# P turned in blocks by VectorE and put in order through DRAM in a Flamingo block on one core

## The edit

- The four tiles of P stay in PSUM (the bank ps_tp), where the exponentials are written. VectorE normalises them there and turns them in blocks of 32x32 with one instruction into SBUF. One DMA stores this 128x512 tile to DRAM, and four DMAs load it back with the blocks in order, in rows of 512 bytes. ScalarE and VectorE split it into high and low parts, now one unit later in their order. TensorE no longer turns P.
- The squares of Q are summed by ScalarE, in four instructions with an accumulator, in place of one instruction and a reduction on VectorE.
- TensorE turns Q of the unit before first in every unit, where it came behind the projection of Q in half of them.
- SyncE's loads are grouped by unit: store P, one weight piece, load P, the other pieces.
- Steps of the router and the first feed-forward tiles are placed elsewhere in the order.

```diff
+        qhat_all = part(GRP)
         qT = part(GRP).rearrange("p (b g s) -> p b g s", b=NB, g=GRP)
-        qhat = part(GRP).rearrange("p (g d) -> p g d", g=GRP)
-        prob = part(GRP).rearrange("p (r k) -> p r k", r=GRP)
+
+        pT = part(GRP)
+
+        p_blocks = part(GRP)
...
+        by_tile_ = lambda t: t[:, :, :].rearrange("p b (h i c) -> p (b h) i c", h=2, i=4)
+        pT_view = pT.rearrange("p (i r c) -> p r i c", i=4, r=GRP)
...
+        prob = ps_tp[:, :].rearrange("p (r k) -> p r k", r=GRP)
...
+            def put_p(turned, half):
+
+                sp.wait_ge(p_turn, turned)
+                sp.dma_start(p_dram[half], p_blocks).then_inc(p_out, 16)
+
+            def get_p(turned, half):
+
+                sp.wait_ge(p_out, turned * 16)
+                sp.wait_ge(pTlo_set, turned)
+                for j in range(4):
+                    src = p_dram[half].rearrange("(i k) (j x) -> j k i x", i=4, j=4)
+                    sp.dma_start(pT[j * 32:(j + 1) * 32, :].rearrange("k (i x) -> k i x", i=4), src[j]).then_inc(p_in, 16)
+
+            def unit_loads(it, s):
+
+                coming = [(it, j) for j in pieces_of(it, s + 1)] if s < UNITS - 1 else [(it + 1, j) for j in pieces_of(it + 1, 0)]
+                if isinstance(it, int) and (it == 0 and s == 0 or it == NIT - 1 and s == UNITS - 1):
+                    coming = []
+                if since(it, s, 2):
+                    turned = it * UNITS + s - 1 if isinstance(it, int) else sp.snap(it * UNITS + (s - 1))
+                    put_p(turned, s % 2)
+                for where, j in coming[:1]:
+                    load_piece(where, j)
+                if since(it, s, 2):
+                    get_p(turned, s % 2)
+                for where, j in coming[1:]:
+                    load_piece(where, j)
...
                 act_e.wait_ge(q_done, i + 1)
-                wait(act_e, q_sum, i)
-                nc.scalar.activation(sq_all, q_bank[s], ACT.Square).then_inc(q_sq, 1)
+                wait(act_e, tq_done, i)
+                for g in range(GRP):
+                    last = nc.scalar.activation(qhat[:, g, :], q_bank[s][:, g * HD:(g + 1) * HD], ACT.Square,
+                                                accum_out=ssq[:, 0, g:g + 1])
+                last.then_inc(q_sq, 1)
 
             def p_high(m):
-                act_e.wait_ge(tp_done, m + 1)
-                nc.scalar.activation(pT_hi[:, :, :].rearrange("p b r -> p (b r)"), ps_tp[:, :], ACT.Copy).then_inc(pThi_set, 1)
+                act_e.wait_ge(p_in, 64 * (m + 1))
+                wait(act_e, o_done, m)
+                nc.scalar.activation(by_tile_(pT_hi), pT_view, ACT.Copy).then_inc(pThi_set, 1)
...
-                    if 1 <= s <= 4:
+                    if since(it, s, 1):
                         q_turned(i - 1)
-                        q_part(i, s)
-                    else:
-                        q_part(i, s)
-                        if since(it, s, 1):
-                            q_turned(i - 1)
+                    q_part(i, s)
+                    if since(it, s, 3):
+                        p_high(i - 3)
                     if start and s in (1, 2):
                         first_turned(s + 1, 0)
+                    if isinstance(it, int) and it == NIT - 2 and s == 3:
...
-                    if since(it, s, 2):
-                        p_high(i - 2)
...
             def sum_q(i):
                 dve.wait_ge(q_sq, i + 1)
-                V.tensor_reduce(ssq[:, 0, :], sq[:, :, :], AX.X, ALU.add).then_inc(q_sum, 1)
-                dve.wait_ge(q_sum, i + 1)
                 V.tensor_scalar(ssq[:, 1, :], ssq[:, 0, :], RMS_EPS * HD, None, ALU.add).then_inc(q_eps, 1)
...
             def p_low(m):
                 dve.wait_ge(pThi_set, m + 1)
-                V.tensor_tensor(pT_lo[:, :, :].rearrange("p b r -> p (b r)"), ps_tp[:, :],
-                                as_fp32(pT_hi[:, :, :]).rearrange("p b r -> p (b r)"), ALU.subtract).then_inc(pTlo_set, 1)
+                V.tensor_tensor(by_tile_(pT_lo), pT_view, as_fp32(by_tile_(pT_hi)), ALU.subtract).then_inc(pTlo_set, 1)
...
-                V.tensor_tensor(prob[:, :, :], prob[:, :, :], rinv[:, :].unsqueeze(2).to_broadcast([P, GRP, HD]),
-                                ALU.mult).then_inc(p_set, 1)
+                V.tensor_tensor(prob, prob, rinv[:, :].unsqueeze(2).to_broadcast([P, GRP, HD]), ALU.mult).then_inc(p_set, 1)
+
+            def turn_p(m):
+
+                dve.wait_ge(p_set, m + 1)
+                wait(dve, p_out, 16 * m)
+                V.transpose(p_blocks.rearrange("p (j r c) -> p j r c", j=4, r=GRP),
+                            ps_tp[:, :].rearrange("p (r j k) -> p j r k", r=GRP, j=4)).then_inc(p_turn, 1)
...
+            def router_scores(k):
+                G = homes[k]
+                rt, r3 = G["rt"], G["r3"]
+                dve.wait_ge(r_exp, k + 1)
+                link(V.tensor_reduce(rt[5], r3[2], AX.X, ALU.add))
+                link(V.reciprocal(rt[6], rt[5]))
+                link(V.tensor_tensor(r3[5], r3[2], bc(rt[6]), ALU.mult))
...
                     if since(it, s, 2):
                         normalise(i - 2)
+                        turn_p(i - 2)
...
                     sum_q(i)
+                    if since(it, s, 3):
+                        p_low(i - 3)
...
                     if since(it, s, 3):
                         o_low(i - 3)
-                    if since(it, s, 2):
-                        p_low(i - 2)
...
-            def turn_p(m):
-                pe.wait_ge(p_set, m + 1)
-                wait(pe, pTlo_set, m)
-                for r in range(GRP):
-                    last = nc.tensor.transpose(ps_tp[:, r * P:(r + 1) * P], prob[:, r, :], ident)
-                last.then_inc(tp_done, 1)
-
             def weigh_v(m, s):
-                pe.wait_ge(pTlo_set, m + 1)
+                pe.wait_ge(pTlo_set, m + 2)
...
             def scores(m, s):
                 pe.wait_ge(qT_set, m + 1)
-                wait(pe, p_set, m)
+                wait(pe, exp_set, m)
...
-                    if 1 <= s <= CELLS:
-                        turned_before()
-                        project_q(i, s, par)
-                    else:
-                        if s == 5:
-                            pe.wait_ge(vlo_set, it * CELLS + CELLS)
-                            pe.wait_ge(k_set, it * CELLS + CELLS)
-                        elif since(it, s, 2):
-                            pe.wait_ge(q_set, i - 1)
-                        project_q(i, s, par, first_chunk if start and s == 0 else None)
-                        turned_before()
+                    turned_before()
+                    if s == 5:
+                        pe.wait_ge(vlo_set, it * CELLS + CELLS)
+                        pe.wait_ge(k_set, it * CELLS + CELLS)
+                    project_q(i, s, par, first_chunk if start and s == 0 else None)
...
-                    if since(it, s, 2):
-                        turn_p(i - 2)
```

More of the change, by code:

```diff
@@ L40, with flamingo_block @@
     ROWS += _n
-def flamingo_block(nc, x, ctx_rows, g_xattn, g_ffn, wq, wk, wv, wo, qnw, knw, gate_w, gate_b, w1, b1, w2, b2, consts, x2_dram, out):
+def flamingo_block(nc, x, ctx_rows, g_xattn, g_ffn, wq, wk, wv, wo, qnw, knw, gate_w, gate_b, w1, b1, w2, b2, consts, x2_dram, p_dram, out):
     fp32, f32r, i32 = mybir.dt.float32, mybir.dt.float32r, mybir.dt.int32
@@ L126, in flamingo_block @@
         xt = [y_free[:, k * ROW:(k + 1) * ROW] for k in range(3)] + [work[:, at_qT:at_qT + ROW]]
-        hx = [khat_all, sq_all]
-        t1 = [xn, prob.rearrange("p r k -> p (r k)")]
+        hx = [khat_all, qhat_all]
+        t1 = [xn, p_blocks]
         f_one, f_two = ([kT_all[:, (2 * k + j) * D:(2 * k + j + 1) * D] for k in range(2)] for j in range(2))
@@ L207, in flamingo_block @@
         y_next, x2_out = sem("y_next"), sem("x2_out")
-        q_done, kv_done, tq_done, tk_done, s_done, tp_done, o_done, y_done = (sem(n) for n in (
-            "q_done", "kv_done", "q_transposed", "k_transposed", "scores_done", "p_transposed", "o_done", "y_done"))
-        q_sq, q_sum, q_eps, q_pow, q_set = (sem(n) for n in ("q_squared", "q_summed", "q_eps", "q_rsqrt", "qhat_set"))
+        q_done, kv_done, tq_done, tk_done, s_done, o_done, y_done = (sem(n) for n in (
+            "q_done", "kv_done", "q_transposed", "k_transposed", "scores_done", "o_done", "y_done"))
+        q_sq, q_eps, q_pow, q_set = (sem(n) for n in ("q_squared", "q_eps", "q_rsqrt", "qhat_set"))
         k_sq, k_eps, k_pow, k_set = (sem(n) for n in ("k_squared", "k_eps", "k_rsqrt", "khat_set"))
         vhi_set, vlo_set, qT_set, kT_set = (sem(n) for n in ("v_hi_set", "v_lo_set", "qT_set", "kT_set"))
-        max_set, exp_set, inv_set, p_set = (sem(n) for n in ("max_set", "exp_set", "inv_set", "p_set"))
+        max_set, exp_set, inv_set, p_set, p_turn, p_out, p_in = (sem(n) for n in (
+            "max_set", "exp_set", "inv_set", "p_set", "p_blocks_turned", "p_out", "pT_in"))
```

(110 more changed lines are left out.)

16 lines of the change are left out of this document (6 added, 10 removed).

## The program it belongs to

```python
q = rms_norm((layernorm(x) @ Wq)...)            # 32 heads
k = rms_norm((concat(context, latents) @ Wk)...) # 8 heads, 128 keys a batch
v = (concat(context, latents) @ Wv)...
probs = softmax(einsum("bhgqd,bhkd->bhgqk", q, k) / sqrt(128))
out = einsum("bhgqk,bhkd->bhgqd", probs, v)
x = x + tanh(g_xattn) * (out @ Wo)
x = x + tanh(g_ffn) * ffn(layernorm(x))          # 2 of 3 experts by a softmax router
```

## Where the time went without the edit

| | before |
|---|---|
| time, median of 3 runs | 1688.79 us |
| profiled execution, its own time | 1688.89 us |
| span of the profiled execution | 1686.5 us |
| TensorE busy | 1656.7 us, 98% |
| VectorE busy | 1071.8 us, 64% |
| ScalarE busy | 869.6 us, 52% |
| GpSimd busy | 645.2 us, 38% |
| DMA queue of the loads | 118.38 MB, 23.2% of 16 engines |
| mean granted TensorE clock | 0.995 |
| the chain that ended last | TensorE 89%, VectorE 5% |

### One profiled run, no edit

How to read it: one execution, slowest core, us unless ns; L and a number is a source line. 1 busy time by engine, 2 the same in 40 slices (tenths; PEclk the granted TensorE clock), 3 DMA queues, 4 the chain that set the end, 5 groups by cost and what they waited for, 6 DMA issues and landing times.

```text
span 1686.5 us, 28554 instructions
## 1 busy us (share of the span) xinstructions
PE 1656.7 (98%) x8908; PEld 1408.9 (84%) x8908; DVE 1071.8 (64%) x2203; ACT 869.6 (52%) x2647; POOL 645.2 (38%) x603
## 2 busy tenths in 40 slices
PE   6999999999999999999999999999999999999998
PEld 5888888888888888888888888888878888788886
DVE  5665566565657566666666666666655676697764
ACT  4655545454645454555545554645454555644443
POOL 3443534353534343443444353435352545400000
PEclk9999999999999999999999999999999999999999
DMA  3321212121312122231312130313131223411111
GB/s 127 124 97 44 87 40 85 44 94 45 109 53 81 45 75 62 63 100 51 99 52 85 44 93 30 108 39 112 37 96 41 80 66 94 138 45 39 47 44 32
DMA packets 75819, 119.92 MB, mean 71 GB/s; under 512 B 10464, under 2 KB 27104, under 8 KB 75744
## 3 DMA queue, kind: packets, MB, share of 16 engines
q1 hardware_dynamic: 74736, 118.38, 23.2%
q10 hardware_dynamic: 1008, 0.59, 0.1%
HBM read 109.97 MB, written 8.98 MB: 71 GB/s over the span
## 4 chain that ended last, share of the span: by engine, by line
PE 89%; DVE 5%; ACT 2%; POOL 1%; issue 1%; DMA 1%; SPq 0%; DVEq 0%; ACTq 0%
PE ps_kv L1310 9%; PE ps_kv L1312 9%; PE ps_kv L1311 9%; PE ps_y L1311 6%; PE ps_y L1312 6%; PE ps_y L1310 6%; PE ps_s L1369 6%; PE ps_q L1310 6%; PE ps_q L1312 6%; PE ps_q L1311 6%; PE ps_tq L1324 3%; PE ps_tp L1351 3%; PE ps_o L1312 3%; PE ps_o L1310 3%; PE ps_o L1311 3%; PE ps_kv L1338 2%
## 5 line engine op out<-in xcount | busy, mean ns | idle before, releaser
L540 POOL TENSOR_TENSOR w_lo<-raw,w_hi 128x512 fp32r<-128x512 f32 x316 | 402.8, 1300 | 0.7 <-ACT w_hi L608 0.7
L535 POOL TENSOR_TENSOR ssq<-ssq,half 128x4 f32<-128x4 f32 x128 | 128.9, 1007 | 650.6 <-DVE ssq L833 650.6
L645 ACT ACTIVATE work<-ps_s,nmax 128x128 f32<-128x128 f32 x512 | 180.9, 366 | 281.3 <-DVE nmax L871 281.3
L1310 PE MATMUL ps_kv<-w_hi,kvt_hi 128*128 128x512 f32 x640 | 259.2, 405 | 0.3 <-DVE work L853 0.3
L1312 PE MATMUL ps_kv<-w_hi,kvt_lo 128*128 128x512 f32 x640 | 251.4, 393 | 0.0
L1311 PE MATMUL ps_kv<-w_lo,kvt_hi 128*128 128x512 f32 x640 | 250.3, 391 | 0.0
L1310 PE MATMUL ps_y<-w_hi,parts 128*128 128x512 f32 x512 | 210.1, 410 | 0.6 <-DVE parts L848 0.6
L1312 PE MATMUL ps_y<-w_hi,parts 128*128 128x512 f32 x512 | 203.5, 397 | 0.0
L1311 PE MATMUL ps_y<-w_lo,parts 128*128 128x512 f32 x512 | 203.3, 397 | 0.0
L637 ACT ACTIVATE work<-ps_kv 128x128 f32<-128x128 f32 x256 | 67.1, 276 | 225.3 <-PE ps_kv L1312 225.2
L608 ACT ACTIVATE w_hi<-raw 128x512 fp32r<-128x512 f32 x316 | 180.2, 645 | 4.1 <-DMA raw<-in_L_xattn_Wo 2.7
(11 more groups left out here) (333 smaller groups left out, 3599.4 us busy)
## 6 DMA issues: line engine op xcount, KB each, us to landing
raw<-in_L_xattn_Wq SPq DMA_DIRECT2D x128, 256.0 KB, 3.0
raw<-in_L_xattn_Wo SPq DMA_DIRECT2D x128, 256.0 KB, 2.7
raw<-in_L_xattn_Wk SPq DMA_DIRECT2D x30, 256.0 KB, 2.8
raw<-in_L_xattn_Wv SPq DMA_DIRECT2D x30, 256.0 KB, 2.8
raw<-in_L_ffn_w SPq DMA_DIRECT2D x24, 256.0 KB, 2.8
x_scratch<-y SPq DMA_DIRECT2D x4, 1024.0 KB, 6.0
y<-x_scratch SPq DMA_DIRECT2D x28, 130.0 KB, 2.6
out<-y SPq DMA_DIRECT2D x28, 128.0 KB, 2.3
```

Source lines behind the costliest of these rows:

```text
L535: pow_ = lambda out, a, n: nc.gpsimd.tensor_tensor(out, a, half[:, 0:n], ALU.pow)
L540: nc.gpsimd.tensor_tensor(piece_home(w_lo, it, j), raw_piece(it, j), as_fp32(piece_home(w_hi, it, j)), ALU.subtract).then_inc(w_lo_set, 1)
L645: last = nc.scalar.activation(prob[:, r, :], ps_s[:, r * HD:(r + 1) * HD], ACT.Exp, bias=nmax[:, r:r + 1], accum_out=rsum[:, r:r + 1])
L1310: mm(out, a_hi_, b_hi_, start=k == 0, stop=False)
```

## Forecast, written ahead of the run

The prediction took TensorE, busy in 98% of the span, to set the time: removing the transposes saves 128 x 0.43 = 55 us, giving 1634 us; late units and unevenness add 10, giving 1644 us, range 1630 to 1682 us.

## Measured

Run time went down by 0.75%.

The changed kernel took 1675.28 us, the median of 4 runs (1674.22 to 1677.9), beside 1688.27 us for the kernel before: a ratio of 0.9925, 95% interval 0.9909 to 0.9941. It is faster by about 13 us. The forecast was 1644 us, with a range of 1630 to 1682 us: the time lies in the range, but only 13 of the 44 us that were forecast came.

What follows compares the result with a forecast made beforehand.

Steps and rivals of the forecast that it cites:

- The saving: On TensorE, removing the four transposes of P shortens each of 128 units by 0.43 us, 55 us in all.
- late units and unevenness: Half of 64 short units late by 0.3 us, plus some unevenness at start and end, cost about 10 us.
- The step of the forecast that failed: TensorE, busy in 98% of the span, sets the time; an instruction taken off it shortens the span if its replacement is never late.
- VectorE gets a turn and loses a sum of the same size: no change: On VectorE, a turn of 128x512 is added and the equally large sum of squares, 0.69 us, goes: no change.
- The danger: P's latency through DRAM: ready at 815.2, wanted at about 814 in short units, late by nothing to half a microsecond.
- The mis-sized term: In the product of P with V, half of 64 short units wait 0.3 us, within the 10 us added.
- The granted clock: TensorE's clock was granted in full throughout the kernel before and was expected to stay so.
- all long waits at the start: TensorE's longest waits are a few microseconds at the start; the stretch shown has no gap.

## Afterwards

### Why the forecast had the right side and the wrong size

**The saving was read rightly.** The step that a unit loses 0.43 us, the distance between starts of matmuls and not their busy time, held: where nothing else limits, an iteration of 8 units went from 88.9 to 85.4 us, 0.44 us a unit. That is about 55 us over 128 units. The forecast took off 10 us for late units and unevenness, which left 44 us. The measured gain is 13 us (1688.27 to 1675.28).

**The main cause of the missing part: a second chain became the limit.** In the short units of the ten iterations in which VectorE also works for the router, the chain row maximum, exponentials (ScalarE), normalising, turn, router's dot, epsilon, power (GpSimd), scaling of Q, two further steps and the next row maximum takes 8.15 us, while TensorE without the transposes needs 7.6. TensorE waited there in all 40 short units for the low part of P, and these units became 30 us longer than they are without the router's work. With the router's vectors cut to 16 columns the kernel took 1650.08 us, 25 us less, and these units fell to 7.6 or 7.7 us. With the one row of 0.69 us put back that sums the squares on VectorE, it took 1720.77 us, slower than the kernel before.

**The step of the forecast that failed** was that TensorE alone sets the time of a unit, so that what is taken off it shortens the span, with VectorE put down as "VectorE gets a turn and loses a sum of the same size: no change". As a count of busy time this is right (1071.8 to 1076.1 us). But it asked whether VectorE's work grows, and not how long its chain is beside the shortened unit of TensorE: 8.15 us beside 7.6. The kernel before already had the answer. Here is its VectorE in a router's unit:

```profile
786.42 0.68 DVE L871 TENSOR_REDUCE nmax<-ps_s 128x4 f32<-128x512 f32 x1
...
792.28 0.69 DVE L838 TENSOR_TENSOR work<-ps_kv,ssq 128x512 f32<-128x512 f32 x1 [1.12 <-POOL ssq L535]
...
794.09 0.68 DVE L843 TENSOR_TENSOR parts<-ps_tp,parts 128x512 fp32r<-128x512 f32 x1
794.68 0.68 DVE L871 TENSOR_REDUCE nmax<-ps_s 128x4 f32<-128x512 f32 x1
```

From row maximum to row maximum it is 8.26 us, already more than the 8.05 us of TensorE's unit. The row maximum began 3.02, 3.14, 3.36, 3.59 and 3.83 us behind the start of its scores in five units in a row of such an iteration (iteration 8), and 1.77 us behind in the next, when the long units had begun. This lag cost nothing, because P was split early: the low part of one P was done at 803.0 and wanted by TensorE only at 806.3. The change took this slack away: without the router's work the split ends 0.2 us before the product with V starts (iteration 2: 14.28 and 14.50 us behind the start of the scores), so every tenth by which the chain is too long reaches TensorE.

**The danger was named, but its mechanism was wrong.** The forecast put 10 us on P coming back late from DRAM in half of the short units. P was back: its store landed after 2.0 us (2.7 estimated) and its loads after 1.9 (2.6 estimated), 1.3 us or more before ScalarE split it in every short unit with router's work, and ScalarE sat idle for P only once in 128 units. P waited for its place behind the squares of Q, which in turn wait for the chain. With one load in place of four, so that P was back 0.5 us sooner, the kernel took 1672.51 us, and the waits in the router's units stayed as they were. The mis-sized term: the late units were not half of 64 by 0.3 us, but 40: unit 4 of ten iterations by 1.45 us and the other three by 0.53 us, 3.0 us an iteration, 30 us in all.

**The chain had a contribution that no count of VectorE's work shows.** GpSimd's power takes 1.01 us in every unit of the kernel before. In the kernel after it takes 1.38 us or a little more in 101 of 128 units, all the router's short units among them. In those VectorE's low split of P, which now reads both operands from SBUF (P came from PSUM before), had begun before the power, 0.17 us in the short units, and the power ended 0.87 us behind the end of the split. Overlap alone does not do it. In 23 other units the split began 0.15 to 0.29 us behind the power, and the power took 1.01 us, as here in iteration 2 (GpSimd, then VectorE):

```profile
251.69 1.01 POOL L576 TENSOR_TENSOR ssq<-ssq,half 128x4 f32<-128x4 f32 x1 [2.42 <-DVE ssq L875]
251.96 0.69 DVE L885 TENSOR_TENSOR parts<-work,parts 128x512 fp32r<-128x512 f32 x1 [0.35 <-ACT parts L667]
```

So the router's dot product costs the chain twice: its own 0.75 us, and 0.37 us because it moves the power behind the start of the split; with the router's vectors cut to 16 columns and the split whole, the power of units 5 to 7 was 1.01 us again. With that split cut to 16 of 512 columns inside the loops the power was 1.01 us again and the kernel took 1659.0 us, 16 us less, of which 11 us are the power in units 5 to 7 and 5 us the shorter split itself in unit 4. The Trainium skill, page "SBUF — State Buffer", section "SBUF: two separate sides", says that VectorE and GpSimd share one pair of ports, an "exclusive lock" that a VectorE operation with two SBUF inputs also takes against a GpSimd operation that reads SBUF, and that the one that starts first has it for its whole instruction while the other blocks. Where VectorE starts first the trace agrees: the power's end follows the split's. Where GpSimd starts first it does not: the split was not held up by the power, and took its usual 0.69 us beside it.

**The rest, smaller.** The last iteration lost 3.2 us against before, where 3.5 should have been gained: SyncE issues the loads of the first feed-forward rows before the store of P, and the store, long ready, is issued only behind them, as the queue's timeline of the kernel after shows:

```profile
1400.58 7.19 SPq L473 DMA_DIRECT2D y<-x_scratch  x6
1407.82 0.59 SPq L433 DMA_DIRECT2D p_scratch<-work  x1
```

Here alone ScalarE sat idle for P, for reasons of the queue, and TensorE waited 3.7 us. The granted clock, which the forecast expected to stay in full, was 0.50 (the 1.2 GHz level) from 1413.6 to 1420.4 us, and the matmuls behind the wait started 0.21 us apart where they were 0.12 before. The stretch behind the last scores is 3.0 us longer. In it TensorE waited once more for the low part of P, 2.5 us, and the clock was 0.50 again for 3.4 us. Iteration 0 gained nothing where about 3 us were due; why was not tried. On the other side the router's steps, which the forecast left out, gave something. In the kernel before TensorE waited 3.7 us in the first unit of iteration 14, and the clock was 0.50 from 1262.8 to 1269.6 us; the forecast overlooked both when it put all long waits at the start and the clock in full throughout. In the changed kernel this unit takes 13.13 us in place of 20.60, 7 us less beyond the transposes. With the steps back in their old places it takes 18.97 us, but unit 4 of the same iteration 1.9 us less, and the kernel took 1677.75 us, 2.4 us more, an amount that the intervals do not separate from nothing.

**The account.** Of the 55 us that the transposes were worth, the router's short units took back 30, the last iteration 7, the start and the stretch behind the last scores together 7, and other units of iterations 1 and 12 to 14 about 5; the first unit of iteration 14 added 7. That gives 13 us, as measured.

What stays open: whether an order on ScalarE and VectorE that splits P sooner would restore the slack. It was not tried, so how much of the 30 us the lost slack alone accounts for is argued from the traces and not shown.

### What to carry to other kernels

When the busiest engine gives up work, first measure the cycle of each other engine from one operation to the same operation a unit later, with the idle times that end in other engines; the saving counts only down to the longest of these cycles, and a share of busy time (64% here) does not show it. Look at the stretch with the most side work, and at a lag that grows from unit to unit: it shows a chain that is already too long and lives on slack. A route with more steps uses up that slack even when each transfer is in time, so moving the result out of PSUM or through DRAM has a price in order and in ports as well as in latency. Where VectorE and GpSimd run side by side, look at which of the two starts first before looking at how long they overlap.

### What the runs showed of the hardware

- GpSimd's power of 128x4 elements takes 1.01 us alone. When VectorE's 128x512 subtraction of two SBUF operands (0.69 us) had begun 0.17 us before it, it took 1.38 us; with the router's dot product (0.86 us, also two SBUF operands) begun up to 0.17 us before it, 1.58 to 1.65 us. In the kernel after and the six runs made from it, it ended 0.86 to 0.88 us behind such a 128x512 operation that had begun first.
- The other way round nothing was lost: with the subtraction begun 0.15 to 0.29 us behind the power, both kept their times, 0.69 and 1.01 us.
- VectorE turned 128x512 float32 values from PSUM in blocks of 32x32 in 0.72 us, the same as its other operations of that size (0.67 to 0.70 us).
- A store of 256 KB landed 2.0 us from its issue, a load of 64 KB in rows of 512 bytes 1.9 us, a load of 256 KB in rows of 2 KB 2.8 us. Each of the small loads held the queue for about 0.47 us, so four of them landed 3.3 us from the first issue, only 0.5 us behind one large load.
- The granted TensorE clock fell to 0.50 (1.2 GHz) for 3.4 or 6.8 us in or just behind waits of TensorE of 3.7 us (kernel before, kernel after) and of 2.5 us (kernel after). With the sum of squares back on VectorE it fell behind six of ten waits of 1.9 to 2.2 us. At 0.50 matmuls of 128x512 started 0.43 us apart, at 1.00 0.23 us.
